# A two-layer graph network on one core: last pass by pairs of chunks, four places for early incidence chunks

## The chip, the core and the metric

One core of one Trainium2 chip. The metric is the device time of one execution in microseconds, as the median of a few runs. The profiled execution is one more run, with a time of its own. TensorE does the matrix products, VectorE (DVE) and ScalarE (ACT) the elementwise work, POOL (GpSimd) and SP (SyncE) issue transfers here.

## What is computed

Cut to what matters; x is 4096 x 256, adj is 4096 x 4096, all in float32:

```python
def gc_layer(x, adj, W):
    return jnp.concatenate([x, adj @ x], axis=1) @ W
h = jnp.maximum(layernorm(x), 0)
h = relu(gc_layer(h, adj, W1)); h = relu(gc_layer(h, adj, W2))
x = x + h
h = jnp.maximum(layernorm(x), 0)
head = (adj > 0).astype(f32)
head = head / jnp.maximum(jnp.sqrt(jnp.sum(head * head, -1, keepdims=True)), 1e-12)
inc = adj + head
return x + (inc @ h) / jnp.sum(inc, -1, keepdims=True)
```

## The kernel before

**Passes, blocks, chunks.** adj is read three times: pass GRAPH_1, pass GRAPH_2, pass HYPER. A pass has 8 blocks (NB) of 512 columns of the result, a block 16 chunks (NC). A chunk is 128 x 1024 numbers of the transposed adj, 0.5 MB, two tiles of 128 rows of the contraction. Block q of 0 to 23 belongs to pass q // 8; chunk n is chunk c = n % 16 of block n // 16.

**A product in three.** Each float32 product is made of three rounded ones (`three`, L1002): high x high, high x low, low x high. So each chunk is split: ScalarE makes `hi` (L623), VectorE then `lo` = raw - hi (L682), and TensorE does 12 matmuls of 512 columns with it (`products`, L1079), accumulating into one of two PSUM halves of `main`. The other factor g, split into `g_hi` and `g_lo` too, stays in SBUF for a whole pass. In passes 0 and 1 the part h @ W is added by `times_wa` after chunks 4 and 9.

**Rings.** Raw chunks arrive in 4 slots (RING) in the first two passes and 8 (HYPER_RING) in the last; `hi` has 4 slots (HI_RING), `lo` 2 and 4. ScalarE makes hi n only when chunk n-4 is done; VectorE makes lo n in the first two passes when chunk n-2 is done. SP loads chunk n+4 once chunk n has been split and otherwise used.

**First pass, beside the products.** VectorE counts the positive numbers of each chunk (`count_chunk`, L740) for the norms of the incidence rows, ahead of the low part. After a block: ScalarE takes h into h_new at c = 1 (TAKE), TensorE multiplies it by WB at c = 3 (MAKE) into `made`, ScalarE makes g_hi of it after its high part at c = 7 (SPLIT_MADE_HI), VectorE makes g_lo at c = 5 (SPLIT_MADE). ScalarE is that far ahead of VectorE in its own program. ScalarE also adds up the first half of adj's rows (`sum_early`, L601), in 64 pieces that arrive in `nat` and `xblk`.

**Second pass.** With the norms known, an incidence chunk is raw + (raw > 0) * norm: a step and a sum on VectorE. 67 of the 128 chunks (MADE) are made here, ahead of the last pass, into one of two places, `acc` and `made_more`, and stored to `inc_mem` by SP right after the load that takes the raw slot (`make_chunk`, L768: step, low part, sum; L343). A step waits until the last store out of its place has landed. After a block: VectorE takes x at c = 1, TensorE turns it at c = 3, then come LN statistics (c = 5), root, rstd (c = 7), the norm on ScalarE and its split (c = 9).

**Last pass.** Made chunks are loaded from inc_mem. Of the other 61, VectorE does step (`step`, L796) and sum (`add`, L812), three chunks ahead (AHEAD), for 53; for 8 (ADDED) it does the step, and a DMA of POOL with accumulate adds it to the raw slot (`add_chunk`, L488). ScalarE waits for that DMA in its order. ScalarE sums the other half of the rows in 32 pieces of 1 MB (`sum_late`, L607), two in flight. After a block VectorE scales and adds the result (`after_hyper`, at c = 9).

**Order of the work.** Each engine's program is written out by hand, with semaphores. An engine works strictly in its order: a waiting instruction holds all behind it. POOL's queue in the first pass has load of h, store of h_new, wait for that store, load of h.

## Time and profile before

| | us |
|---|---|
| median of 3 runs | 1245.19 |
| lowest, highest | 1242.85, 1246.03 |
| profiled execution, its own time | 1249.75 |
| its span, first to last instruction | 1248.0 |
| TensorE busy (95% of the span) | 1180.1 |
| VectorE busy (80%) | 1003.2 |
| ScalarE busy (48%) | 599.7 |
| granted clock of TensorE, mean | 0.983 |

The busy time of TensorE counts matmuls that are pipelined and overlap, so 95% is the share of the time in which some matmul ran. DMA moved 370.66 MB, a mean of 297 GB/s.

### The profile page before, as it was taken

To read this page: it belongs to the slowest core of one execution; us is meant where nothing else is said; L and a number is where in the kernel's file an instruction comes from. 1 tells how busy PE (TensorE), PEld (TensorE's weight loads), DVE (VectorE), ACT (ScalarE), POOL (GpSimd) and SP (SyncE) were. 2 spreads that over 40 slices of the span, in tenths; PEclk is the share of its full clock that TensorE was granted. 3 is DMA by queue.
4 is the path that set the end of the run, shared out by engine and by line. 5 is a ranking of instruction groups with operands and counts; after the bars stand their busy time and mean duration, and the time that the engine had idled before them with its cause. 6 is when DMAs were issued, how large, how long until landed. Compare 5 with 4: busy or idle time off the path is not lost.

```text
span 1248.0 us, 15141 instructions
## 1 busy us (share of the span) xinstructions
PE 1180.1 (95%) x5349; PEld 975.7 (78%) x5349; DVE 1003.2 (80%) x1087; ACT 599.7 (48%) x714; POOL 66.9 (5%) x120
## 2 busy tenths in 40 slices
PE   4999999999999998999899999996999999898998
PEld 4888888888888886887787787785777787677887
DVE  6978878878878776987888788896787886777886
ACT  5655656556556532433243343343565564555432
POOL 1000000000000000000010000000000000000000
PEclk9999999999999998999999999998999999999999
DMA  8668987978879868898798888889899999989871
GB/s 335 227 230 287 335 325 271 351 289 321 318 266 346 312 208 295 289 317 289 262 317 293 293 299 307 304 282 326 293 361 336 360 367 336 331 319 314 268 234 69
DMA packets 99386, 370.66 MB, mean 297 GB/s; under 512 B 10928, under 2 KB 10992, under 8 KB 95216
## 3 DMA queue, kind: packets, MB, share of 16 engines
q1 hardware_dynamic: 84512, 316.71, 70.1%
q0 software_dynamic: 14800, 52.99, 13.8%
q8 instruction: 43, 0.70, 0.2%
q14 instruction: 31, 0.25, 0.1%
HBM read 305.14 MB, written 60.33 MB: 293 GB/s over the span
## 4 chain that ended last, share of the span: by engine, by line
PE 73%; DMA 10%; DVE 9%; issue 4%; ACT 2%; SPq 0%; DVEq 0%; POOL 0%; ACTq 0%
PE main L1003 23%; PE main L1005 23%; PE main L1004 23%; DMA inc_mem<-made_more 3%; DMA inc_mem<-acc 3%; DVE lo L682 3%; DMA raw<-step_added 2%; ACT hi L623 1%; PE made L1003 1%; PE made L1005 1%; PE made L1004 1%; DVE lo_more L682 1%; DMA h_mem<-h_new 1%; DVE acc L788 1%; DVE made_more L788 1%
## 5 line engine op out<-in xcount | busy, mean ns | idle before, releaser
L1003 PE MATMUL main<-hi,g_hi 128*128 128x512 f32 x1536 | 608.8, 396 | 47.3 <-DVE lo L682 35.9
L1004 PE MATMUL main<-hi,g_lo 128*128 128x512 f32 x1536 | 603.1, 393 | 0.0
L1005 PE MATMUL main<-lo,g_hi 128*128 128x512 f32 x1280 | 503.0, 393 | 0.0
L623 ACT ACTIVATE hi<-raw 128x1024 fp32r<-128x1024 f32 x320 | 330.6, 1053 | 294.2 <-DMA raw<-adj_t 195.2
L682 DVE TENSOR_TENSOR lo<-raw,hi 128x1024 fp32r<-128x1024 f32 x288 | 351.7, 1222 | 104.3 <-PE main L1005 52.8
L1003 PEld LDWEIGHTS main<-hi,g_hi 128*128 128x128 f32 x1536 | 291.9, 190 | 119.3 <-ACT hi L623 32.0
L1004 PEld LDWEIGHTS main<-hi,g_lo 128*128 128x128 f32 x1536 | 292.0, 190 | 58.9
L1005 PEld LDWEIGHTS main<-lo,g_hi 128*128 128x128 f32 x1280 | 242.9, 190 | 51.6
L750 DVE SCALAR_TENSOR_TENSOR acc<-raw,acc 128x1024 f32<-128x1024 f32 x120 | 146.1, 1217 | 0.7
L1005 PE MATMUL main<-lo_more,g_hi 128*128 128x512 f32 x256 | 100.4, 392 | 0.0
L610 ACT ACTIVATE rows_late<-rows_late 128x2048 f32<-128x2048 f32 x32 | 61.3, 1917 | 67.4 <-DMA rows_late<-adj_rows 67.4
L623 ACT ACTIVATE hi<-raw_more 128x1024 fp32r<-128x1024 f32 x64 | 66.0, 1052 | 37.2 <-PE main L1005 33.4
L682 DVE TENSOR_TENSOR lo_more<-raw,hi 128x1024 fp32r<-128x1024 f32 x32 | 38.8, 1220 | 22.5 <-ACT hi L623 21.3
L1005 PEld LDWEIGHTS main<-lo_more,g_hi 128*128 128x128 f32 x256 | 48.4, 189 | 10.4
L604 ACT ACTIVATE xblk<-xblk 128x1024 f32<-128x1024 f32 x32 | 33.9, 1060 | 46.9 <-DMA xblk<-adj_rows 46.9
L407 POOL DMA_DIRECT2D h_old<-h_mem x32 | 17.2, 536 | 719.3 <-PE main L1005 667.9
L604 ACT ACTIVATE nat<-nat 128x1024 f32<-128x1024 f32 x32 | 33.9, 1059 | 38.0 <-DMA nat<-adj_rows 38.0
L784 DVE SCALAR_TENSOR_TENSOR acc<-raw,rn_row 128x1024 f32<-128x1024 f32 x30 | 36.5, 1218 | 12.7 <-DMA inc_mem<-acc 12.7
L682 DVE TENSOR_TENSOR lo_more<-raw_more,hi 128x1024 fp32r<-128x1024 f32 x32 | 38.9, 1220 | 9.6 <-ACT hi L623 9.6
L784 DVE SCALAR_TENSOR_TENSOR made_more<-raw,rn_row 128x1024 f32<-128x1024 f32 x29 | 35.3, 1218 | 11.6 <-DMA inc_mem<-made_more 11.6
L682 DVE TENSOR_TENSOR lo<-raw_more,hi 128x1024 fp32r<-128x1024 f32 x32 | 38.9, 1219 | 5.1 <-ACT hi L623 5.1
L788 DVE TENSOR_TENSOR acc<-raw,acc 128x1024 f32<-128x1024 f32 x35 | 42.6, 1218 | 0.0
(125 smaller groups left out, 826.3 us busy)
## 6 DMA issues: line engine op xcount, KB each, us to landing
raw<-adj_t SPq DMA_DIRECT2D x287, 512.0 KB, 5.6
rows_late<-adj_rows SPq DMA_DIRECT2D x32, 1024.0 KB, 9.5
inc_mem<-acc SPq DMA_DIRECT2D x35, 512.0 KB, 6.4
raw_more<-inc_mem SPq DMA_DIRECT2D x34, 512.0 KB, 7.1
raw<-inc_mem SPq DMA_DIRECT2D x33, 512.0 KB, 5.4
h_old<-h_mem POOLq DMA_DIRECT2D x32, 512.0 KB, 5.7
nat<-adj_rows SPq DMA_DIRECT2D x32, 512.0 KB, 6.1
xblk<-adj_rows SPq DMA_DIRECT2D x32, 512.0 KB, 6.2
```

What stands on the lines that cost most here:

```text
L407: pool.dma_start(h_old[:, :, :].bitcast(f32), h_mem[layer_of(q), q % NB, k, :, :, :]).then_inc(h_loaded, 16)
L604: nc.scalar.activation(rows_early[j % 2], rows_early[j % 2], ACT.Copy, accum_out=early_sums[:, tile, part:part + 1]).then_inc(rows_used, 1)
L610: nc.scalar.activation(rows_late[:, j % 2, :], rows_late[:, j % 2, :], ACT.Copy, accum_out=late_sums[:, tile, part:part + 1]).then_inc(row ...
L623: nc.scalar.activation(hi_at(n), raw_at(n), ACT.Copy).then_inc(hi_ready, 1)
L682: return nc.vector.tensor_tensor(dest, value, high.bitcast(f32), ALU.subtract)
L750: ins = nc.vector.scalar_tensor_tensor(out=acc[:, :], in0=raw_at(n), scalar=0.0, in1=acc[:, :], op0=ALU.is_gt, op1=ALU.add)
L784: nc.vector.scalar_tensor_tensor(out=wide(place), in0=wide(raw_at(n)), scalar=0.0, in1=scale_of(q), op0=ALU.is_gt, op1=ALU.mult).then_inc( ...
L788: nc.vector.tensor_tensor(place, raw_at(n), place, ALU.add).then_inc(made_ready, 1)
L1003: nc.tensor.matmul(dest, stationary[HI], moving[HI], start=start, stop=False)
L1004: nc.tensor.matmul(dest, stationary[LO], moving[HI], start=False, stop=False)
L1005: return nc.tensor.matmul(dest, stationary[HI], moving[LO], start=False, stop=stop)
```

## The change

- **Last pass by pairs.** Chunks are taken two at a time, 64 pairs in an order of their own (PAIRS): high part, low part, step and sum are one instruction each over 128 x 2048. Raw slots are 6 pairs, hi 3 pairs, lo 2 pairs, the step has one place. Pair i + 1 is summed and pair i + 2 stepped ahead of low part i. There are no DMA adds any more: VectorE does all sums. Pair 0 is split chunk by chunk.
- **Second pass.** MADE has 62 chunks: every even one in six blocks, eight in block 8, six in block 15. They have four places (acc, made_1 to made_3). VectorE's order in a chunk is low part, sum of the chunk before, step of this one (`make_step`, `make_sum`), where it was step, low part, sum. TensorE turns x at c = 2, statistics at 4, rstd at 6, norm at 7 and 8.
- **Rings.** RING is 5, HI_RING 3, LO_RING 2.
- **Rows.** The late rows come in 64 pieces of 0.5 MB, four in flight.
- **POOL.** h_new is stored before the load of h that waits for TensorE, and the wait for the store is moved to the loads of the next pass.
- **LN.** rstd's steps have a semaphore of their own.
- The start of the last pass: first sums of x one pair after another (take at pair 0, turn after pair 1, statistics at 2, rstd at 3, norm at 4, split at 5).

```diff
-RING, HYPER_RING = 4, 8
-HI_RING = 4
-LO_RING, HYPER_LO_RING = 2, 4
+RING, HI_RING, LO_RING = 5, 3, 2
-MADE = [(0, 3, 6, 8, 9, 11, 12, 14)] + [(0, 2, 4, 6, 8, 10, 12, 14), (0, 2, 4, 5, 7, 9, 11, 13, 14)] * 3
-MADE += [(0, 2, 4, 6, 8, 10, 12, 14)]
-ADDED = [10] + [9, 10] * 3 + [9]
+EVEN = ((0, 2), (4, 6), (8, 10), (12, 14))
+ODD = ((1, 3), (5, 7), (9, 11), (13, 15))
+ALTERNATE = tuple(pair for both in zip(EVEN, ODD) for pair in both)
+PAIRS = [((0, 2), (4, 6), (8, 9), (1, 3), (10, 12), (5, 7), (11, 13), (14, 15))]
+PAIRS += [ALTERNATE] * 6
+PAIRS += [ALTERNATE[:6] + ((12, 13), (14, 15))]
+MADE_PAIRS = [(0, 1, 2, 4)] + [(0, 2, 4, 6)] * 6 + [(0, 2, 4)]
+PAIR_RING, HI_PAIRS, LO_PAIRS = 6, 3, 2
+PLACES = 4
-STATS, ROOT, RSTD, NORM, SPLIT_NORM = 5, 5, 7, 9, 9
+TURN, STATS, ROOT, RSTD, NORM, SPLIT_NORM = 2, 4, 5, 6, 7, 9
...
-        made_place = [acc[:, :], made_more[:, :]]
+        made_place = [acc[:, :], made_1[:, :], made_2[:, :], made_3[:, :]]
...
+            for i in range(4):
+                load_pair(i)
+            for i in range(4, NB * NP):
+                load_pair(i)
+                while late < PIECES and (late < LATE_RING or late_at(late - LATE_RING) + 6 <= i):
                     load_late_rows(late)
...
             for q in range(1, NB):
+                store_h(q)
                 load_h(q, 1)
-                store_h(q)
                 load_h(q + 1, 0)
...
-            def add_chunk(n):
-                b = n // NC % NB
-                pool.wait_ge(step_done, steps(n))
-                pool.dma_start(raw_at(n), step_added[:, b % ADD_RING, :], accum_op=ALU.add
-                               ).then_inc(inc_added[b % ADD_RING], 16)
...
+            def split_pair(i):
+                if pair_made(i):
+                    act.wait_ge(pair_full[i % PAIR_RING], 16 * pair_loads(i))
+                else:
+                    act.wait_ge(inc_ready, steps(i))
...
+                act.wait_ge(chunk_done, max(2 * CHUNKS, first(i - HI_PAIRS) + 2))
+                nc.scalar.activation(hi_pair(i), pair_at(i), ACT.Copy).then_inc(hi_ready, 2)
...
+            for q in range(1, 2 * NB):
                 for c in range(NC):
                     n = q * NC + c
+                    if q < NB and c:
+                        count_chunk(n)
+                    split_chunk(n)
...
+                    if is_made(n - 1):
+                        make_sum(n - 1)
+                    if is_made(n):
+                        make_step(n)
...
+            for i in range(NB * NP):
+                b, j = i // NP, i % NP
+                if i and i + 1 < NB * NP and not pair_made(i + 1):
+                    add(i + 1)
+                if i and i + 2 < NB * NP and not pair_made(i + 2):
+                    step(i + 2)
+                split_pair(i)
...
+                if b and j == FINISH:
+                    after_hyper(2 * NB + b)
```

How instructions move on VectorE, in two places. First, the second pass around a made chunk and its successor, before; acc and made_more are the two places:

```order
L784 SCALAR_TENSOR_TENSOR acc<-raw,rn_row 128x1024
L682 TENSOR_TENSOR lo<-raw,hi 128x1024
L788 TENSOR_TENSOR acc<-raw,acc 128x1024
L682 TENSOR_TENSOR lo<-raw,hi 128x1024
L784 SCALAR_TENSOR_TENSOR made_more<-raw,rn_row 128x1024
```

And the second pass of the change, with places made_2 and made_3:

```order
L725 TENSOR_TENSOR lo<-raw,hi 128x1024
L831 SCALAR_TENSOR_TENSOR made_2<-raw,rn_row 128x1024
L725 TENSOR_TENSOR lo<-raw,hi 128x1024
L838 TENSOR_TENSOR made_2<-raw,made_2 128x1024
L725 TENSOR_TENSOR g_lo0<-nat,g_hi0 128x1024
L725 TENSOR_TENSOR lo<-raw,hi 128x1024
L831 SCALAR_TENSOR_TENSOR made_3<-raw,rn_row 128x1024
```

The step stood ahead of its chunk's low part and now stands behind it; the sum stands behind the low part of the next chunk.

Second, the end of the second pass and the start of the last, before (the last chunks' low parts, then steps and sums of the last pass ahead of its first low part):

```order
L682 TENSOR_TENSOR lo<-raw,hi 128x1024
L809 SCALAR_TENSOR_TENSOR acc<-raw,rn_row 128x1024
L814 TENSOR_TENSOR raw<-raw,acc 128x1024
L809 SCALAR_TENSOR_TENSOR acc<-raw,rn_row 128x1024
L814 TENSOR_TENSOR raw<-raw,acc 128x1024
L682 TENSOR_TENSOR lo<-raw,hi 128x1024
```

And of the change (raw_first, raw_last and raw hold pairs, hi_last and lo_last are further pairs of hi and lo):

```order
L725 TENSOR_TENSOR lo<-raw,hi 128x1024 x4
L725 TENSOR_TENSOR lo<-raw_first,hi 128x1024 x2
L885 SCALAR_TENSOR_TENSOR xblk<-main,xblk 128x1024
L851 SCALAR_TENSOR_TENSOR step<-raw,rn_row 128x2048
L725 TENSOR_TENSOR lo_last<-raw_first,hi_last 128x2048
L856 TENSOR_TENSOR raw<-raw,step 128x2048
L725 TENSOR_TENSOR lo<-raw,hi_last 128x2048
L733 BN_STATS stats<-made 128x6 x4
```

Both low parts of pair 0 now come ahead of the take of x and of the first step; steps and sums cover two chunks.

## Rows read from the trace of the kernel before

**Rows 1.** The page, costliest groups: count | busy us, mean ns | idle before us, releaser.
```profile
L1003 PE MATMUL main<-hi,g_hi 128*128 128x512 f32 x1536 | 608.8, 396 | 47.3 <-DVE lo L682 35.9
```

**Rows 2.** Windows: stretches of blocks 3, 8, 10, 11, 12, 14, 15, 16, 17-21, 18, 22.
```profile
core 0: us, PE busy (x) PEld busy (x) DVE busy (x) ACT busy (x) POOL busy (x), PEclk, DMA share, GB/s
148.26:197.82 49.56, 49.56 (x233) 41.55 (x232) 39.83 (x36) 27.95 (x38) 2.00 (x3) 1.00 0.86 316
446.67:504.37 57.70, 52.19 (x234) 42.71 (x232) 39.95 (x41) 18.88 (x21) 3.06 (x5) 0.94 0.78 259
551.85:608.88 57.03, 50.95 (x214) 41.20 (x213) 45.13 (x57) 20.78 (x23) 2.64 (x5) 0.94 0.84 280
608.88:656.15 47.27, 47.27 (x215) 39.14 (x213) 42.52 (x50) 18.95 (x22) 3.17 (x6) 1.00 0.88 300
656.15:711.75 55.60, 50.62 (x214) 41.02 (x212) 44.54 (x52) 20.79 (x23) 2.64 (x5) 0.94 0.86 294
758.88:812.85 53.97, 49.41 (x214) 40.02 (x212) 44.43 (x53) 20.18 (x23) 2.64 (x5) 0.97 0.84 291
812.85:869.90 57.05, 47.55 (x214) 38.89 (x212) 44.77 (x53) 19.83 (x22) 2.66 (x5) 0.96 0.89 304
869.90:918.90 49.00, 47.84 (x200) 38.40 (x201) 41.71 (x50) 27.57 (x31) 3.06 (x5) 0.95 0.87 316
918.90:1156.65 237.75, 222.66 (x962) 180.41 (x961) 186.22 (x167) 133.27 (x136) 15.77 (x26) 0.99 0.94 339
966.00:1010.67 44.67, 44.09 (x194) 35.89 (x192) 35.96 (x32) 28.09 (x30) 3.04 (x5) 1.00 0.99 370
1156.65:1200.31 43.66, 43.66 (x194) 36.06 (x193) 38.38 (x38) 17.14 (x17) 3.07 (x5) 1.00 0.81 258
```

**Rows 3.** Waits of VectorE: us in total, times, longest.
```profile
DVE acc L784 <- DMA inc_mem<-acc: 14.7, 7, 4.0
DVE made_more L784 <- DMA inc_mem<-made_more: 14.3, 9, 2.9
DVE made_more L784 <- DMA h_mem<-h_new: 6.8, 1, 6.8
DVE acc L809 <- DMA inc_mem<-acc: 7.1, 1, 7.1
```

**Rows 4.** Waits of ScalarE, and its row sum from the page.
```profile
ACT xblk L604 <- DMA xblk<-adj_rows: 46.9, 25, 6.4
ACT nat L604 <- DMA nat<-adj_rows: 38.0, 24, 5.9
ACT hi L623 <- DMA raw<-step_added: 30.3, 6, 9.9
...
L610 ACT ACTIVATE rows_late<-rows_late 128x2048 f32<-128x2048 f32 x32 | 61.3, 1917 | 67.4 <-DMA rows_late<-adj_rows 67.4
```

**Rows 5.** Timeline of ScalarE in block 3: start us, us.
```profile
212.64 1.01 ACT L535 ACTIVATE g_hi<-made 128x1024 fp32r<-128x1024 f32 x1
215.01 1.06 ACT L623 ACTIVATE hi<-raw 128x1024 fp32r<-128x1024 f32 x1 [1.35 <-PE main L1005]
```

**Rows 6.** Timeline of VectorE in block 3, and in block 10.
```profile
213.69 1.22 DVE L682 TENSOR_TENSOR g_lo<-made,g_hi 128x1024 fp32r<-128x1024 f32 x1 [3.09 <-ACT g_hi L535]
214.83 1.21 DVE L750 SCALAR_TENSOR_TENSOR acc<-raw,acc 128x1024 f32<-128x1024 f32 x1
...
568.57 1.42 DVE L690 BATCH_NORM_STATS2 stats<-made 128x6 f32<-128x256 f32 x4
570.51 0.16 DVE L703 TENSOR_SCALAR nmean<-mv 128x4 f32<-128x4 f32 x1
```

**Rows 7.** Timeline of TensorE: first product of chunk 6 of block 3.
```profile
218.83 0.39 PE L1003 MATMUL main<-hi,g_hi 128*128 128x512 f32 x1
```

**Rows 8.** Groups of VectorE by form.
```profile
L759 DVE TENSOR_TENSOR count_fold<-acc 128x512 fp32r<-128x512 f32 x8 | 5.5, 684 | 0.0
```

**Rows 9.** The page, DMA issues: count, KB each, us to landing.
```profile
rows_late<-adj_rows SPq DMA_DIRECT2D x32, 1024.0 KB, 9.5
```

More of the change, by code:

```diff
@@ L265, in made_slot, with pair_loads, made_before, made_number @@
+        def pair_loads(i):
+            return 2 * (i // PAIR_RING + 1)
+        def is_made(n):
+            return CHUNKS <= n < 2 * CHUNKS and n % NC in MADE[n // NC % NB]
+        def made_before(b):
+            return sum(len(MADE[a]) for a in range(b))
+        def made_number(b, c):
+            return made_before(b) + MADE[b].index(c)
         def made_slot(k):
-            return 0 if k < 2 else k % 2
+            return k % 2 if k < 4 else (k - 2) % PLACES
         def made_uses(k):
@@ L270, in made_uses, with place_uses @@
             return sum(made_slot(a) == made_slot(k) for a in range(k + 1))
-        MADE_ALL = sum(len(m) for m in MADE)
-        def is_added(n):
-            return n % NC == ADDED[n // NC % NB]
-        def steps(n):
-            return sum(not is_made(a) for a in range(2 * CHUNKS, n + 1))
-        def sums(n):
-            return sum(not is_made(a) and not is_added(a) for a in range(2 * CHUNKS, n + 1))
-        def step_at(n):
-            b = n // NC % NB
-            if is_added(n):
-                return step_added[:, b % ADD_RING, :]
-            if n < 2 * CHUNKS + STEP_ALONE or sums(n) % 2:
-                return acc[:, :]
-            return step_more[:, :]
+        def place_uses(place):
+            return sum(made_slot(a) == place for a in range(MADE_ALL))
@@ L293, in row_scale, with pair_made, steps @@
+        def pair_made(i):
+            return i % NP in MADE_PAIRS[i // NP]
+        def steps(i):
+            return sum(not pair_made(a) for a in range(i + 1))
         def row_scale(q):
@@ L670, in _ @@
                         take_row(3, row_late)
-                    if (q, c) == (2 * NB + 3, 8):
-                        take_row(4, row_late)
-                    if (q, c) == (2 * NB + 6, 8):
-                        take_row(5, row_late)
+            for i in range(NB * NP):
+                split_pair(i)
+                if i == LAST_ROOT:
+                    ln_root(NB + LN_HEAD, IT)
+                if i == LAST_NORM:
+                    for part in range(2):
+                        norm_x(2 * NB, part)
+                    g_hi_of_x(2 * NB)
+                while late < PIECES and late_at(late) <= i and i:
+                    sum_late(late)
+                    late += 1
+                if i == 3 * NP + 4:
+                    take_row(4, row_late)
+                if i == 6 * NP + 4:
+                    take_row(5, row_late)
         @block.vector
```

554 lines of the change are left out of this document (291 added, 263 removed).

## Prediction

> **What bounds the kernel now.** The first view is the page, with a span of 1248.0 us, and in it the costliest group: TensorE sat idle 47.3 us before the first matmul of a triple, nearly all of it waiting for VectorE's low part [rows 1]. TensorE is the bound, and what can be won is its idle time and what follows from it. The windows [rows 2] cut the span into blocks (block q is block q mod 8 of pass q div 8, 16 chunks each, cut at the start of the block's first product). A block of the first pass without a stall takes 49.56 us and is busy for all of it, one of the second 47.27, one of the last 43.66 (2.73 us a chunk). Everything above these is loss: block 8 8.1 us, blocks 10, 12 and 14 9.8, 8.3 and 6.7, block 15 9.8, block 16 4.5 (its floor has 0.8 us of transposes more), blocks 17 to 21 together 237.75 - 5 x 43.66 = 19.5. That is 67 us. Part of it is the granted clock: its mean is 0.94 to 0.97 in blocks 8, 10, 12, 14, 15 and 16, where part of the time was at 1.2 instead of 2.4 GHz after TensorE had stood idle, and 1.00 in block 11 and in the first pass.
>
> Whose wait is it? In the second pass VectorE's waits show it [rows 3]: 14.7 and 14.3 us for the store of an early incidence chunk to free one of only two places, 6.8 us once for a store of h, and 7.1 us once, at the start of the last pass, for the last store out of acc. Each stands ahead of a low part that TensorE needs, since the step comes before the low part. In the last pass ScalarE waits 30.3 us in six pieces for the DMA add [rows 4], with all later high parts queued behind it. The first pass has nothing to win: TensorE hardly idles there.
>
> **Second pass (blocks 8 to 15).** Low part first takes the store wait out from ahead of TensorE's need, and four places make the wait itself go: a place comes round every 8 chunks, 22 us, against some 5 between two uses of a place today. Nine made chunks a block become eight, alternating, as in block 11, which has no stall today. VectorE's load for two chunks is 2 low parts, 1 step, 1 sum, 4 x 1.14 = 4.6 us (1.14 from the starts 213.69 and 214.83 in [rows 6]) of 5.4, so nothing new is late. Load of the next raw chunk: the sum now comes a chunk later, the ring has one slot more, so a load is issued as many chunks ahead as before; cost 0. I take 47.3 us for blocks 10, 12, 14 and 15: gain 9.7 + 8.3 + 6.7 + 9.75 = 34.4. Block 8 also loses the wait for h, since POOL stores h before it waits for TensorE; a burst of other transfers stays there, which may cost between 0 and all of the 8.1 us; nearest to it is block 11 with nearly the same traffic and no stall, so I leave 1.5, and 0.6 for what comes next: gain 6.0.
>
> **First pass (blocks 1 to 8): a new wait.** HI_RING goes from 4 to 3. ScalarE's high part n now needs chunk n-3 done instead of n-4. In chunk 5 of each block VectorE waits for g_hi, which ScalarE makes only after the high part of chunk 7. Today that is free: high part 7 and g_hi end at 213.65, g_lo starts at 213.69, after an idle 3.09 us that hides it [rows 5, 6]. With three slots high part 7 needs chunk 4 done, what high part 8 waits for today: it starts at 215.01, after 1.35 us of idle time caused by TensorE. Then g_hi 0.95 later ends at 216.97; VectorE does g_lo (1.14), the count of chunk 6 (1.14), low part 6 (1.23): ready at 220.5. TensorE wants it at 218.83 [rows 7]. Stall 1.7 us, in blocks 1 to 7: +11.9 us. In block 8 no count lies between: 0.6, counted above. Its ends: 0 if some of that order has slack that I miss, 3.4 if every stall also delays the row sums once.
>
> **Last pass.** The DMA adds go: 8 transfers, and 8 times the wait. VectorE does the adds itself, but in pairs: 128x512 takes 684 ns [rows 8], 128x1024 about 1.22 us, so 0.535 us per 512 columns, and 128x2048 about 2.29, with starts 2.20 apart (1.14 + 1.07). Two pairs cost 2 low parts, 1 step, 1 sum: 8.8 us of 10.9. The result of a block adds 2.3 and is absorbed in two pairs. So the steady state holds, VectorE at about 86%. The starts don't. At the start of the pass (chunk 255 done = 0) VectorE has the second half of low part 0, the take of x, step 3 and low part 1 ahead of TensorE's 5.45: 1.15 + 1.15 + 2.2 + 2.3 = 6.8, stall 1.35. Then ScalarE: behind high part 1 stand the sums of three row pieces, issued only once chunk 255 is done, behind 1 MB of chunks. Row pieces of 1 MB land in 9.5 us [rows 9]; I take 10 for the third half-size one, its sum ends at 11.2, high part 2 (1.9 us, as the 128x2048 row sum [rows 4]) at 13.1, low part 2 at 15.3 against 13.05: 2.3. Next come LN statistics (568.57 to 570.67, 2.1 us [rows 6]) and four unmade pairs nearly in a row, each with a step and a sum: VectorE needs 2.1 + 4.4 = 6.5 where TensorE needs 5.45 (1.0), then 1.0 of rstd and 6.6 (2.2), then 6.6 (1.15), then 0.1. Together 8.1 us over a floor of 44.5: block 16 takes 52.6, a loss of 3.6 against 49.00. The last block has three unmade pairs in a row at its end behind the previous result; the same count gives 1.5 us. The wait that the transition had in block 15 is gone, since the first step now comes after low part 0 and waits for no store.
>
> Blocks 17 to 21 lose 19.5 us now. The adds cause most of it, but DMA is also near its end: share 0.94 and 339 GB/s over the five blocks [rows 2], and 0.99 with 370 GB/s in block 18, the fastest. At TensorE's floor the same work without adds has 218.3 us. Share 0.94 of 237.75 is 223.5 us of transfer; five adds of 0.5 MB take off at least 5 x 0.524 MB at 370 GB/s = 7 us, at most twice that as an add also reads its target: 209.5 to 216.5, 0.96 to 0.99 of 218.3. It just fits. Six pairs in raw slots are loaded some three pairs, 16 us, ahead of use. I leave 3 us: 221.3 us, gain 16.5. Bounds: 0 left, or all that DMA needs above 0.96 of it, 7.5, and with waits of the row sums 10 more. The row pieces are halved, 64 for 32; bytes are equal, so I count them in this range.
>
> **A rule against this.** The rows show the row pieces landing in 9.5 us for 1 MB [rows 9] while many others were in flight. The Trainium skill's page DMA: Bandwidth & Descriptors (Anatomy of one DMA) puts a transfer at about 2.0 us fixed plus bytes over 436e3, so that twice as many pieces pay the fixed part twice; 32 x 2.0 = 64 us if they ran one by one would make the sum 1269. The trace does not bear that out: the share of 0.94 needs overlapped transfers.
>
> **Sum**, against the profiled execution's 1249.75: first pass +11.9, block 8 -6.0, blocks 10, 12, 14, 15 -34.4, block 16 +3.6, blocks 17 to 21 -16.5, block 22 0 (43.66 is the floor), block 23 +1.5. That is -39.9, 1209.9. The median of the runs is 1245.19, 4.6 lower, so the forecast is 1205. The change of the LN semaphores and of the memory layout costs nothing: the same instructions in the same places, covered by TensorE.
>
> **Rivals**, all for the median.
> 1. *The shorter ring is free.* If high part 7 and g_hi are early enough all the same, +12 goes: 1193. For: 3.09 us of idle time before g_lo. Against: the row at 215.01 says that TensorE released it.
> 2. *Transfers bound the last pass.* Blocks 17 to 21 keep 10 us more, block 16 some 3 more: 1218. For: share 0.99 in block 18. Against: adds are gone, the ring is deeper.
> 3. *The stall only changes its name.* In the second pass ScalarE waits for raw loads too; if each gone store wait becomes a wait for a raw chunk, blocks 8, 10, 12, 14 and 15 keep half of their 42.5: about 1226. Against: block 11 has two places, four slots, eight made chunks, and no stall.
> 4. *Slower: row sums starve the high parts of the first pass.* ScalarE waits 46.9 + 38.0 = 84.9 us for row pieces there [rows 4], with four slots of high parts to cover it. With three, what of it exceeds the cover goes to TensorE. All of it: 1205 + 85 = 1290. It makes the kernel slower as soon as about 40 of the 85 us come through. Against: row loads are tied to raw loads and so are issued one chunk earlier with five slots.
>
> **Chances.** Forecast 0.50, rival 1 0.17, rival 2 0.18, rival 3 0.09, rival 4 0.06. The range 1187 to 1227 takes in rivals 1 to 3 with a few us of their own for the unknown costs. A measurement here can tell about 0.3% (3.7 us) from no change. Faster than that: all but rival 4 and a part of rival 3's tail, 0.92; within it 0.03; slower 0.05.
>
> **What the new profile would show.** Right: no wait of VectorE for a store of inc_mem; blocks 10, 12, 14, 15 at 47.3 us; in blocks 1 to 7 one idle of about 1.7 us before chunk 6, VectorE's wait before g_lo at about 6 us; block 16 at 52 to 53; blocks 17 to 21 near 44.3 each with the DMA share above 0.95. Wrong: blocks 1 to 7 still at 49.56 (rival 1), waits for rows_late or raw in blocks 17 to 21 that TensorE feels (2), waits for raw loads in the second pass (3), first-pass blocks above 52 (4). The point I trust least is block 16.

## The result, and the profile after

| | before | after |
|---|---|---|
| median of the runs on the same chip, us | 1245.36 (4 runs) | 1208.14 (4 runs) |
| lowest, highest | 1242.85, 1246.03 | 1207.70, 1210.91 |
| profiled execution, its own time | 1249.75 | 1210.91 |
| its span | 1248.0 | 1209.1 |
| granted clock of TensorE, mean | 0.983 | 0.994 |

The change makes the kernel faster: the ratio is 0.9709, with a 95% interval of 0.969 to 0.9729. The forecast was 1205, 3 us less.

First the windows, cut as in [rows 2], here of blocks 3, 8, 10, 11, 12, 15, 16, 17 to 21 and 23:

```profile
core 0: us, PE busy (x) PEld busy (x) DVE busy (x) ACT busy (x) POOL busy (x), PEclk, DMA share, GB/s
201.61:253.09 51.48, 49.82 (x233) 41.46 (x232) 39.64 (x36) 29.24 (x39) 2.00 (x3) 1.00 0.83 299
459.35:509.70 50.35, 49.83 (x233) 41.49 (x232) 40.52 (x40) 19.10 (x20) 3.08 (x5) 1.00 0.86 302
556.99:604.16 47.17, 47.17 (x214) 39.12 (x212) 42.71 (x55) 19.86 (x22) 2.67 (x5) 1.00 0.91 316
604.16:651.45 47.29, 47.29 (x215) 39.14 (x214) 42.30 (x51) 20.00 (x23) 3.14 (x6) 1.00 0.93 318
651.45:698.61 47.16, 47.16 (x213) 39.12 (x212) 42.27 (x50) 19.85 (x22) 2.67 (x5) 1.00 0.91 319
792.91:840.04 47.13, 47.13 (x213) 39.12 (x212) 36.58 (x45) 19.85 (x22) 2.66 (x5) 1.00 0.94 338
840.04:895.92 55.88, 48.79 (x202) 38.92 (x200) 48.46 (x38) 35.10 (x43) 2.13 (x4) 0.94 0.96 366
895.92:1113.67 217.75, 217.75 (x962) 180.20 (x961) 191.19 (x94) 129.47 (x141) 11.21 (x21) 1.00 0.95 351
1157.34:1205.14 47.80, 45.53 (x193) 36.93 (x191) 34.91 (x18) 11.52 (x6) 1.60 (x3) 0.96 0.16 60
```

Blocks 10, 12 and 15 have come down from 57.03, 55.60 and 57.05 to the 47.1 to 47.2 of a block without a stall. Blocks 17 to 21 take 217.75 us, 43.55 each, with TensorE busy for all of it; before, they took 237.75. Block 3 has become longer, 51.48 for 49.56, and of its time TensorE idles 1.66 us. Block 16 has too, 55.88 for 49.00, and block 23, 47.80, is 4.1 us longer than before.

Term by term, against the profiled execution of before (block lengths are the distances of the first products' starts):

| | forecast | measured | before, after |
|---|---|---|---|
| blocks 1 to 7 | +11.9 | +12.9 | 348.0, 360.9 |
| block 8 | -6.0 | -7.35 | 57.70, 50.35 |
| blocks 10, 12, 14, 15 | -34.4 | -35.0 | 223.65, 188.64 |
| blocks 9, 11, 13 | 0 | -0.2 | 141.9, 141.7 |
| block 16 | +3.6 | +6.9 | 49.00, 55.87 |
| blocks 17 to 21 | -16.5 | -20.0 | 237.75, 217.75 |
| block 22 | 0 | 0.0 | 43.66, 43.67 |
| block 23 | +1.5 | +4.1 | 43.68, 47.80 |
| sum | -39.9 | -38.8 (of the executions' own times) | |

So the sum is closer than its terms, and that part of the agreement is luck: blocks 16 and 23 came out 3.3 and 2.6 us dearer, the first pass 1.0, and three other terms gained 5.4 us more than forecast.

The page's costliest groups, the waits of VectorE, and those of ScalarE (us in total, times, longest) answer to [rows 1, 3, 4]:

```profile
L1061 PE MATMUL main<-hi,g_hi 128*128 128x512 f32 x1200 | 470.1, 392 | 12.2 <-DVE lo L725 12.2
L1061 PE MATMUL main<-hi_last,g_hi 128*128 128x512 f32 x336 | 133.3, 397 | 9.4 <-DVE lo_last L725 5.7
L637 ACT ACTIVATE rows_late<-rows_late 128x1024 f32<-128x1024 f32 x64 | 66.9, 1047 | 16.5 <-DMA rows_late<-adj_rows 16.2
rows_late<-adj_rows SPq DMA_DIRECT2D x64, 512.0 KB, 7.9
```

```profile
DVE g_lo L725 <- ACT g_hi L555: 56.8, 11, 6.5
DVE lo L725 <- ACT hi_last L658: 5.9, 1, 5.9
```

```profile
ACT rows_late L637 <- DMA rows_late<-adj_rows: 16.2, 12, 6.8
```

TensorE's idle time before these triples is 12.2 + 9.4 = 21.6 us where it was 47.3; the page has them in two groups now, by the tile of the high part. No wait of VectorE for a store out of inc_mem's places or of h is left in its list. The wait for g_hi is the one that the shorter ring made. ScalarE waits 16.2 us for late row pieces, where it waited 67.4 [rows 4], and the wait for the DMA add is gone. A piece of 0.5 MB lands in 7.9 us, where 1 MB took 9.5 [rows 9]. The Trainium skill's page DMA: Bandwidth & Descriptors (section Anatomy of one DMA) states about 2.0 us fixed plus bytes over 436e3 for a transfer on POOL's path. SP issues these pieces, and the trace doesn't agree with an estimate by that formula: 3.2 us for 0.5 MB, 1.2 less than for 1 MB, where 7.9 us, 1.6 less, was measured. The 1269 us of the prediction, with every fixed part paid in turn, are ruled out by the 1208 measured.

**The stall of the first pass**, in block 3, on ScalarE and on VectorE (start us, us, in brackets the idle time before it and what ended it):

```profile
218.77 1.06 ACT L644 ACTIVATE hi<-raw 128x1024 fp32r<-128x1024 f32 x1 [2.18 <-PE main L1063]
219.74 1.01 ACT L555 ACTIVATE g_hi<-made 128x1024 fp32r<-128x1024 f32 x1
```

```profile
220.78 1.22 DVE L725 TENSOR_TENSOR g_lo<-made,g_hi 128x1024 fp32r<-128x1024 f32 x1 [6.41 <-ACT g_hi L555]
221.92 1.22 DVE L792 SCALAR_TENSOR_TENSOR acc<-raw,acc 128x1024 f32<-128x1024 f32 x1
```

High part 7 waits 2.18 us for TensorE, g_hi comes behind it, and g_lo starts 6.41 us after VectorE ran out of work, with the count of chunk 6 and its low part behind. In [rows 5, 6] g_lo came before TensorE needed anything of what stands behind it. From chunk 5 to chunk 6 it is 4.54 us in place of 2.72, a stall of 1.82 where 1.7 was forecast, in each of seven blocks.

**The start of the last pass** (block 16 begins at 840.04), on VectorE and on ScalarE:

```profile
841.39 1.22 DVE L885 SCALAR_TENSOR_TENSOR xblk<-main,xblk 128x1024 f32<-128x1024 f32 x1
843.35 2.29 DVE L851 SCALAR_TENSOR_TENSOR step<-raw,rn_row 128x2048 f32<-128x2048 f32 x1 [0.75 <-DMA raw<-adj_t]
845.56 2.28 DVE L725 TENSOR_TENSOR lo_last<-raw_first,hi_last 128x2048 fp32r<-128x2048 f32 x1
847.76 2.28 DVE L856 TENSOR_TENSOR raw<-raw,step 128x2048 f32<-128x2048 f32 x1
855.92 2.29 DVE L725 TENSOR_TENSOR lo<-raw,hi_last 128x2048 fp32r<-128x2048 f32 x1 [5.87 <-ACT hi_last L658]
```

```profile
852.83 1.06 ACT L637 ACTIVATE rows_late<-rows_late 128x1024 f32<-128x1024 f32 x1 [0.43 <-DMA rows_late<-adj_rows]
853.89 1.90 ACT L658 ACTIVATE hi_last<-raw 128x2048 fp32r<-128x2048 f32 x1
```

Low part 1 (845.56) has the step of pair 3 ahead of it, which waited 0.75 us for its raw pair: TensorE stood 2.51 us. High part 2 (853.89) has three row sums ahead of it, the last of them at 852.83, and VectorE waits 5.87 us for it: TensorE stood 2.42 us. Then 1.62 us before pair 4 and 1.30 before pair 5. That is 7.85 us of stalls before pairs 1, 2, 4 and 5, where the prediction counted 8.1. The rest is in the clock, as three short windows show (PEclk is the granted clock):

```profile
848.97:852.38 3.41, 3.41 (x9) 2.67 (x8) 1.07 (x1) 2.28 (x4) 0.00 (x0) 0.50 1.02 418
859.21:862.62 3.41, 3.41 (x10) 2.66 (x9) 3.34 (x10) 2.19 (x4) 0.00 (x0) 0.50 1.03 408
1186.89:1190.30 3.41, 3.33 (x8) 2.68 (x9) 3.41 (x2) 1.19 (x1) 0.00 (x0) 0.50 0.07 29
```

Behind each of the two longest stalls of block 16, and behind one of 2.43 us in block 23, TensorE works 3.4 us at 1.2 in place of 2.4 GHz. The chunks run there take 4.4 us for 2.72, so each costs 1.6 to 1.7 us more.

### The profile page after: what moved, and what is told of

It is laid out like the page before. It is cut to its first block, busy times and chain, and to the rows that moved or that the text cites. A ratio compares the mean times of both kernels' runs of the same rounds, so it can differ in the third digit from the quotient of the medians.

```text
span 1209.1 us, 14796 instructions
## 1 busy us (share of the span) xinstructions
PE 1166.1 (96%) x5349; PEld 969.7 (80%) x5349; DVE 1002.4 (83%) x966; ACT 601.8 (50%) x715; POOL 59.6 (5%) x112
## 3 DMA queue, kind: packets, MB, share of 16 engines
HBM read 305.14 MB, written 57.70 MB: 300 GB/s over the span
## 4 chain that ended last, share of the span: by engine, by line
PE 89%; DVE 5%; issue 2%; ACT 2%; DMA 1%; SPq 0%; DVEq 0%; ACTq 0%
PE main L1061 29%; PE main L1063 28%; PE main L1062 28%; DVE lo L725 1%; DMA rows_late<-adj_rows 1%; PE made L1063 1%; PE made L1061 1%; PE made L1062 1%; DVE lo_last L725 1%; DVE acc L792 1%; ACT hi L644 1%; PE turned L1078 1%; ACT g_hi L555 1%; DVE stats L733 1%; PE made L1131 1%
## 5 line engine op out<-in xcount | busy, mean ns | idle before, releaser
L1061 PE MATMUL main<-hi,g_hi 128*128 128x512 f32 x1200 | 470.1, 392 | 12.2 <-DVE lo L725 12.2
L1062 PE MATMUL main<-hi,g_lo 128*128 128x512 f32 x1200 | 467.1, 389 | 0.0
L1061 PEld LDWEIGHTS main<-hi,g_hi 128*128 128x128 f32 x1200 | 225.3, 188 | 62.1 <-ACT hi L644 14.5
L1062 PEld LDWEIGHTS main<-hi,g_lo 128*128 128x128 f32 x1200 | 225.4, 188 | 45.4
L1061 PE MATMUL main<-hi_last,g_hi 128*128 128x512 f32 x336 | 133.3, 397 | 9.4 <-DVE lo_last L725 5.7
L1062 PE MATMUL main<-hi_last,g_lo 128*128 128x512 f32 x336 | 132.8, 395 | 0.0
L1063 PE MATMUL main<-lo_last,g_hi 128*128 128x512 f32 x256 | 100.8, 394 | 0.0
L1061 PEld LDWEIGHTS main<-hi_last,g_hi 128*128 128x128 f32 x336 | 64.3, 191 | 24.7 <-issue 11.1
L637 ACT ACTIVATE rows_late<-rows_late 128x1024 f32<-128x1024 f32 x64 | 66.9, 1047 | 16.5 <-DMA rows_late<-adj_rows 16.2
L1062 PEld LDWEIGHTS main<-hi_last,g_lo 128*128 128x128 f32 x336 | 64.2, 191 | 13.3
```

Of the source, the lines that this page charges most:

```text
L637: nc.scalar.activation(rows, rows, ACT.Copy, accum_out=late_sums[:, tile, part:part + 1]).then_inc(rows_used, 1)
L1061: nc.tensor.matmul(dest, stationary[HI], moving[HI], start=start, stop=False)
L1062: nc.tensor.matmul(dest, stationary[LO], moving[HI], start=False, stop=False)
L1063: return nc.tensor.matmul(dest, stationary[HI], moving[LO], start=False, stop=stop)
```

## The experiments

Each ratio is to the kernel before on the same chip, with its 95% interval; it is estimated from the runs themselves and is not quite the quotient of the medians. Blocks are timed in the profiled execution.

**1. The ring of high parts.** The change, with g_hi made after high part 6:

```diff
-TAKE, MAKE, SPLIT_MADE_HI, SPLIT_MADE = 1, 3, 7, 5
+TAKE, MAKE, SPLIT_MADE_HI, SPLIT_MADE = 1, 3, 6, 5
```

> The changed kernel, with one number altered: ScalarE makes g_hi of a first-pass block right after the high part of chunk 6, not 7. Theory (three hi slots make the high part of chunk 7, and g_hi behind it, wait for chunk 4): high part 6 needs chunk 3 only, g_hi is ready before VectorE asks for it at chunk 5's end or nearly, the idle time of about 1.8 us before chunk 6 goes from blocks 1 to 7 (51.5 to 49.6 us each) and 0.7 us from block 8; in all about 13.5 us less than the changed kernel, near 1194.5. Rival (row sums or the later raw loads make ScalarE late): blocks 1 to 7 stay at 51 us or more.

Measured: 1194.71 us, ratio 0.9609 (0.9578 to 0.964). The window of block 3, and g_lo in it:

```profile
196.33:245.90 49.57, 49.57 (x234) 41.54 (x233) 39.84 (x36) 29.25 (x39) 2.01 (x3) 1.00 0.89 307
```

```profile
211.70 1.23 DVE L725 TENSOR_TENSOR g_lo<-made,g_hi 128x1024 fp32r<-128x1024 f32 x1 [2.66 <-ACT g_hi L555]
```

The block takes 49.57 us again; g_lo waits 2.66 us, near the 3.09 of [rows 6], and that is hidden. One number gives back 13.4 us by the medians, 12.4 by the ratios. And the reverse, the kernel before with the short ring alone:

```diff
-HI_RING = 4
+HI_RING = 3
```

> The kernel before with HI_RING = 3 and nothing else. Theory: blocks 1 to 7 rise from 49.6 to 51.5 us each and block 8 a little, 13 to 14 us in all; the second pass hardly moves since its high parts wait for raw loads anyway. Time about 1259, up to 1265 if the last pass, where four slots fed four lo slots, loses too. Rival (the first-pass loss comes from another part of the change, as five raw slots or the order on POOL): 1245, blocks 1 to 7 at 49.6.

Measured: 1253.66 us, ratio 1.0101 (1.0072 to 1.013). Blocks 1 to 7 take 51.5 us each, chunk 6 comes 4.54 us after chunk 5, the same as in the change. The two runs together show that the ring and the place of g_hi make this stall, and nothing else of the change does. The median is 12.0 us above that of before, and these blocks take 12.7 us more than in the trace of before. The other blocks of this kernel vary much: its runs lie between 1246.0 and 1260.2 us, and in the profiled one, the fastest, they lost 16 us less than in the trace of before.

**2. The row sums at the start of the last pass.** The change, with the late rows three pairs later:

```diff
 def late_at(j):
-    return (49 * j) // PIECES
+    return 3 + (45 * j) // PIECES
```

> The changed kernel with the late row sums spread over pairs 3 to 47 instead of 0 to 48. Theory: ScalarE's high part of pair 2 no longer stands behind three row pieces that land 9 us and more after the start of the pass, so the stall of 2.4 us before pair 2 goes, with it the 1.7 us at 1.2 GHz behind it; block 16 falls from 55.9 to about 51.5, blocks 17 to 21 stay at 43.5. Time about 1204. Rival (the stall before pair 2 is VectorE's, or the denser row pieces starve later blocks): block 16 stays above 54, or blocks 17 to 21 rise above 43.7.

Measured: 1208.24 us, ratio 0.9721 (0.9683 to 0.9758), no gain: block 16 takes 56.01 us. Two rows of VectorE in it say why:

```profile
844.36 2.29 DVE L851 SCALAR_TENSOR_TENSOR step<-raw,rn_row 128x2048 f32<-128x2048 f32 x1 [1.58 <-DMA raw<-adj_t]
858.41 1.43 DVE L733 BATCH_NORM_STATS2 stats<-made 128x6 f32<-128x256 f32 x4 [5.15 <-PE made L1131]
```

High part 2 came early and the stall before pair 2 was nearly gone. But the step of pair 3 now waited 1.58 us for its raw pair, the stall before pair 1 grew to 3.3 us, and TensorE worked 6.8 us at half clock behind it; the turned x, which VectorE waits for at 858.41, came later with it. The cause that was named was real, and taking it away alone bought nothing.

**3. The result in the last block.** The change, with the result of block 22 taken at pair 1:

```diff
-                if b and j == FINISH:
+                if b and j == (1 if b == NB - 1 else FINISH):
```

> The changed kernel, but in the last block VectorE scales and adds the previous result after pair 1 instead of pair 4. Theory: the stall of 2.4 us before chunk 10 of block 23 is VectorE's backlog of three unmade pairs in a row on top of these 2.4 us; spread over the slack of pairs 1 to 4 it vanishes, and with it the stretch at 1.2 GHz: block 23 falls from 47.8 to about 43.7, time about 1204. Rival (the clock stretch or the three pairs alone make the loss): block 23 above 46, or a new wait for x or the degrees, whose loads then are due three pairs earlier.

Measured: 1205.69 us, ratio 0.9699 (0.9655 to 0.9742), where 1204 was expected. Block 23 takes 44.13 us with 0.36 of stall, for 47.80. Block 16, untouched, took 55.99, with 4.5 us before pair 2 and 0.4 in place of the 1.6 before pair 4: its stalls move about between executions, and their sum does less (7.85 us in the change, 8.7 here).

**4. What took the 35 us out of the second pass: places or order?** Two kernels, each with half of that part of the change. Two places:

```diff
-PLACES = 4
+PLACES = 2
...
-            return k % 2 if k < 4 else (k - 2) % PLACES
+            return k % 2
...
-                    for place in (1, 2):
+                    for place in (1,):
```

> The change with two places for early incidence chunks in place of four; the order (low part, sum of the chunk before, step) stays. It asks which part of the change took the 35 us out of blocks 10, 12, 14 and 15. Theory: the order does it, since a step that waits now has its chunk's low part ahead of it, and eight alternating made chunks leave 4 chunks (11 us) between two uses of a place: blocks 10 to 15 stay at 47.2 us, VectorE may wait some us in all for stores out of inc_mem but TensorE does not feel it, and the median is 1206 to 1211. Rival: the number of places does it; then a wait for a store of 1 to 4 us comes back and delays the next low part, and blocks 10, 12 and 14 take 49 to 53 us each, the median 1214 to 1230.

And four places with the step first:

```diff
                         count_chunk(n)
+                    if is_made(n):
+                        make_step(n)
                     split_chunk(n)
...
-                    if is_made(n):
-                        make_step(n)
```

> The change with its four places, but the step of a made chunk ahead of its low part again, as before. The other half of the question. Theory: with four places no step waits for a store, so the order costs nothing in steady state: blocks 10 to 15 at 47.2 to 47.5 us, at most 1 us more at the start of the second pass or where statistics fall together with a step, and the median is 1207 to 1212. Rival: the order matters by itself, since the step holds up every second low part by 1.14 us: blocks 10, 12 and 14 take 48 us or more each, the median 1213 or more. If both this run and the one with two places stay at 47.2, either part alone is enough.

Measured: 1214.21 us, ratio 0.9761 (0.9735 to 0.9786), and 1215.05, ratio 0.9769 (0.9743 to 0.9795). Block 10 with two places, then blocks 10 and 12 with the step first:

```profile
560.16:607.33 47.17, 47.17 (x213) 39.12 (x212) 43.11 (x56) 19.84 (x22) 2.67 (x5) 1.00 0.91 318
```

```profile
559.78:607.91 48.13, 47.58 (x213) 38.88 (x212) 42.66 (x56) 20.08 (x22) 2.67 (x5) 1.00 0.91 313
655.63:703.56 47.93, 47.42 (x214) 39.04 (x212) 42.06 (x50) 20.08 (x22) 2.67 (x5) 1.00 0.92 309
```

With two places, blocks 9 to 15 are the same to 0.02 us as with four. What four places are worth is in block 8, which takes 54.61 us: chunks 8, 9 and 10 are all made there, a step waits 2.46 us for a store out of acc, and half-clock time follows. With the step first, blocks 9 to 15 take 0.4 to 1.0 us more each and block 8 1.9. So neither is needed for most of the 35 us: over blocks 8 to 15 the four places are worth 4.3 us and the low part first 6.9, by the ratios 6.5 and 7.5, and neither of the expected medians (1206 to 1211, 1207 to 1212) held. Both fell into the rival's range; the rival's blocks of 49 us or more did not come with two places, those of 48 or more nearly did with the step first (48.13, 47.93, 47.94). What both kernels still had in common with the change was the table of made chunks. The kernel before with that alone:

```diff
-MADE = [(0, 3, 6, 8, 9, 11, 12, 14)] + [(0, 2, 4, 6, 8, 10, 12, 14), (0, 2, 4, 5, 7, 9, 11, 13, 14)] * 3
-MADE += [(0, 2, 4, 6, 8, 10, 12, 14)]
+MADE = [(0, 3, 6, 8, 9, 11, 12, 14)] + [(0, 2, 4, 6, 8, 10, 12, 14)] * 7
-ADDED = [10] + [9, 10] * 3 + [9]
+ADDED = [10] + [9] * 7
```

> The kernel before with one table changed: blocks 10, 12 and 14 make the eight even chunks ahead of the last pass, as block 11 does, in place of nine in an irregular order. Two places, step first and the DMA adds stay. It asks whether the table alone took the 35 us. Theory: two made chunks next to each other (4, 5 and 13, 14) were what waited for the store of a place, so blocks 10, 12 and 14 take 47.1 to 47.5 us (57.0, 55.6, 54.0 now), VectorE's waits for stores out of inc_mem fall from 36 us to 15 or less, block 15 keeps its 56 to 57, and the three chunks more that the last pass has to make cost it at most 3 us: the median is 1219 to 1225. Rival: the step ahead of the low part is what stalls; then these blocks keep 50 us or more each and the median is 1232 or more.

Measured: 1220.08 us, ratio 0.9815 (0.9789 to 0.9842), the median as expected. Blocks 10, 12, 14 and 15:

```profile
550.33:597.49 47.16, 47.16 (x213) 39.12 (x212) 42.80 (x55) 19.97 (x22) 2.65 (x5) 1.00 0.94 325
644.76:692.27 47.51, 47.33 (x213) 38.96 (x212) 41.45 (x50) 20.04 (x23) 2.65 (x5) 1.00 0.94 323
739.73:787.85 48.12, 47.32 (x213) 38.96 (x212) 41.78 (x51) 19.76 (x23) 2.65 (x5) 1.00 0.92 317
787.85:839.14 51.29, 47.70 (x213) 38.90 (x213) 45.44 (x53) 20.88 (x23) 2.67 (x5) 1.00 0.86 298
```

Three entries in a table, and blocks 10, 12 and 14 are at 47.16, 47.51 and 48.12 us, 23.8 less than before, with two places, the step first and the DMA adds all kept. In the trace of before their stalls stand before chunks 6 and 14, each right behind two neighbours of the old table (4, 5 and 13, 14). The new table has no neighbours and also one chunk fewer in each block; the two were not separated. Block 15 lost 5.8 us as well, which was not expected: three made chunks fewer change which place the last store leaves from, and the wait of 7.1 us for it [rows 3] is gone; a raw chunk is waited for there, 1.4 us.

**5. What took 20 us out of blocks 17 to 21: the DMA adds or the pairs?** The kernel before, with VectorE doing the eight sums, chunk by chunk:

```diff
         def is_added(n):
-            return n % NC == ADDED[n // NC % NB]
+            return False
...
-                add_chunk(q * NC + ADDED[b])
```

> The kernel before, with VectorE doing the sums of the eight chunks that a DMA adds there; chunk by chunk as before, no pairs. Theory: ScalarE's 30.3 us of waits for the DMA add make the loss of blocks 17 to 21 (19.5 us), so these take 44.5 us each or less, together 218 to 225 in place of 237.75, and the median is 1229 to 1235; VectorE has one sum of 1.14 us more in a block, which it has room for. Rival: transfers (share 0.94) or VectorE's work chunk by chunk make it, and the blocks keep 46 us or more, together 230 to 238, the median 1238 or more; then it is the pairs and the deeper ring that gained the 20 us.

Measured: 1222.78 us, ratio 0.9841 (0.9804 to 0.9879), below the 1229 to 1235 expected. Blocks 15, 16 and 17 to 21:

```profile
814.79:871.12 56.33, 47.58 (x214) 38.88 (x212) 44.78 (x53) 19.96 (x22) 2.66 (x5) 0.96 0.88 309
871.12:920.04 48.92, 47.76 (x201) 38.87 (x201) 43.97 (x52) 27.79 (x31) 2.13 (x4) 0.94 0.84 311
920.04:1137.77 217.73, 217.73 (x962) 180.20 (x961) 190.98 (x171) 134.85 (x136) 11.21 (x21) 1.00 0.97 360
```

Blocks 17 to 21 take 217.73 us: what the pairs take, 217.75. Taking the adds away is enough for all of the gain there. The DMA share is 0.97, or 211 us of transfer, for 223.5 before: a DMA add of 0.5 MB cost about 2.5 us of the 16 engines' time, 1.4 to 2.8 being the bounds in the forecast. This kernel's block 23 takes 43.68 us against 47.80 with pairs, so at the end of the pass the pairs cost 4.1 us in the change. Its block 16 takes 48.92 against 55.88, but that is not a price of pairs: here the first steps and sums of the last pass stand ahead of its first low part, and TensorE waits for them at the end of block 15, 8.9 us. Blocks 15 and 16 together take 105.25 us here and 103.0 in the change.

**6. The orders mended together.** The change with g_hi after high part 6, the late rows later, the result early in the last block, and:

```diff
-                if i and i + 2 < NB * NP and not pair_made(i + 2):
+                if i > 1 and i + 2 < NB * NP and not pair_made(i + 2):
                     step(i + 2)
                 split_pair(i)
+                if i == 1:
+                    step(3)
```

> The change with the orders mended that the runs so far point to: ScalarE makes g_hi after high part 6 in place of 7; the result of the block before comes at pair 1 of the last block; the late rows begin three pairs later; and, new, VectorE's third step of the last pass comes after the low part of pair 1 in place of ahead of it, so that its wait for the raw pair does not hold up that low part. Theory: block 16 loses its stalls before pairs 1 and 2 and the half-clock stretch behind them, and takes 48 to 51 us (56 before this), the last block 44, blocks 1 to 7 49.6: the median is 1183 to 1189. Rival: in block 16 VectorE's work only bunches up later (statistics, then four pairs with a step and a sum each), so that the stall moves to pairs 3 to 5 and block 16 keeps 53 us or more: 1190 to 1194.

Measured: 1188.6 us, ratio 0.9555 (0.9529 to 0.958). Block 16 takes 52.07 us, above the 48 to 51 expected and below the rival's 53. Its stalls before pairs 1 and 2 are gone, and one of 3.67 us has come before pair 3:

```profile
840.46 2.29 DVE L851 SCALAR_TENSOR_TENSOR step<-raw_last,rn_row 128x2048 f32<-128x2048 f32 x1 [2.21 <-DMA raw_last<-adj_t]
842.67 2.28 DVE L725 TENSOR_TENSOR lo_last<-raw,hi 128x2048 fp32r<-128x2048 f32 x1
```

It is the same form once more: the step of pair 5 waits 2.21 us for its raw pair, and low part 3 stands behind it. So that step was moved too:

```diff
-                if i > 1 and i + 2 < NB * NP and not pair_made(i + 2):
+                if i > 3 and i + 2 < NB * NP and not pair_made(i + 2):
                     step(i + 2)
                 split_pair(i)
-                if i == 1:
-                    step(3)
+                if i in (1, 3):
+                    step(i + 2)
```

> The run with the orders together, and in it one step more moved: the step of pair 5, which waited 2.2 us there for its raw pair ahead of low part 3, comes after low part 3. Theory: the stall of 3.6 us before pair 3 goes, and the 1.7 us at 1.2 GHz behind it too; up to 1 us of it comes back before pair 4, since VectorE is behind by then: block 16 47 to 49 us (52.07), the median 1182 to 1186. Rival: low part 3 was late for VectorE's load, not for that wait, and the stall moves to pair 4 in full with its half-clock stretch: block 16 at 51 us or more, the median 1187 to 1190.

Measured: 1186.76 us, ratio 0.9552 (0.9526 to 0.9577). Block 16, and VectorE in it:

```profile
824.23:873.98 49.75, 45.06 (x201) 36.63 (x200) 47.45 (x38) 30.05 (x34) 2.13 (x4) 1.00 0.97 367
```

```profile
843.58 2.28 DVE L856 TENSOR_TENSOR raw_last<-raw_last,step 128x2048 f32<-128x2048 f32 x1
845.99 2.29 DVE L851 SCALAR_TENSOR_TENSOR step<-raw_first,rn_row 128x2048 f32<-128x2048 f32 x1
848.20 2.28 DVE L725 TENSOR_TENSOR lo<-raw_last,hi_last 128x2048 fp32r<-128x2048 f32 x1
```

The stall moved to pair 4 in full, 3.72 us, as the rival had it, but the clock stayed at 1.00. Block 16 is 2.3 us shorter; 1.7 of them are the half-clock price that this one execution did not pay, and only some 0.6 are the order's. The block lies between what was expected and the rival. No transfer is waited for now; the sum of pair 5 and the step of pair 6 stand ahead of low part 4. The last run put low part 4 ahead of both:

```diff
-                if i and i + 1 < NB * NP and not pair_made(i + 1):
+                if i and i != 4 and i + 1 < NB * NP and not pair_made(i + 1):
                     add(i + 1)
-                if i > 3 and i + 2 < NB * NP and not pair_made(i + 2):
+                if i > 5 and i + 2 < NB * NP and not pair_made(i + 2):
                     step(i + 2)
                 split_pair(i)
-                if i in (1, 3):
+                if i == 4:
+                    add(5)
+                if i in (1, 3, 4, 5):
                     step(i + 2)
```

> The run with the step of pair 5 later, and in it the low part of pair 4 ahead of the sum of pair 5 and the step of pair 6, and the step of pair 7 behind low part 5. In the run before this one TensorE's only stall of block 16 over 0.4 us was 3.7 us before pair 4, with the sum and the step (4.6 us) ahead of that low part and no transfer waited for. Theory: it was only the order; the stall before pair 4 goes, about 1 us each comes back before pairs 5 and 6, as ScalarE gets the sum of pair 5 2.2 us later: block 16 takes 47.5 to 49 us (49.75), the median 1184.5 to 1187. Rival: VectorE is simply behind in work by 3 to 4 us there, and the whole stall moves on to pair 5: block 16 at 49.5 us or more, the median 1186 to 1189. The medians may not tell these apart; the block's length does.

Measured: 1186.65 us, ratio 0.9557 (0.9529 to 0.9585). Block 16:

```profile
825.46:875.37 49.91, 46.57 (x202) 37.89 (x201) 48.55 (x38) 30.74 (x35) 2.13 (x4) 0.97 0.98 370
```

It takes 49.91 us: the stall before pair 4 went and one of 3.07 us stands before pair 5, with half-clock time behind. The rival held. VectorE is busy for 48.55 of the 49.91 us, and what is left of block 16 is its work and no longer its order. The three kernels of this experiment are the fastest of the study, 1.6% under the change by the ratios (0.9555, 0.9552, 0.9557), and can't be told from each other by them.

**7. What are the pairs worth?** The kernel before with single chunks, and with what the other runs had shown to matter: no DMA adds, an alternating table, the low part first, h of block 8 stored before the load that waits for TensorE:

```diff
+MADE = [(0, 3, 6, 8, 10, 12, 14)] + [(0, 2, 4, 6, 8, 10, 12, 14)] * 6
+MADE += [(0, 2, 4, 6, 8, 10, 12)]
...
+            store_h(NB)
             load_h(NB, 1)
             load_x_cols(0)
-            store_h(NB)
...
                 place = made_place[made_slot(k)]
+                split_chunk(n)
...
-                split_chunk(n)
                 dve.wait_ge(made_step, k + 1)
```

> The kernel before, chunk by chunk in the last pass, without DMA adds, with 62 made chunks that alternate (seven in blocks 8 and 15), the low part of a made chunk ahead of its step, and h of block 8 stored ahead of the load that waits for TensorE; two places, four slots of hi, no pairs. It asks what the pairs are worth. Theory: nothing; the gain of the last pass came from taking away the DMA adds, and pairs only made its start and end coarser. Then blocks 1 to 7 take 49.6, block 8 at most 52, blocks 9 to 15 47.2 (15 up to 52), block 16 49, blocks 17 to 23 43.5 to 43.7 each, and the median is 1178 to 1188. Rival: single chunks overload VectorE in the last pass (3.4 us for an unmade chunk against 2.72), so that with three sums more than in the run without adds blocks 17 to 23 lose 1 us or more each, the median 1190 or more.

Measured: 1200.07 us, ratio 0.9662 (0.9634 to 0.969), outside the 1178 to 1188 expected and in the rival's range. Blocks 8, 10, 15, 16 and 17 to 21, and VectorE at the end of block 15:

```profile
444.52:494.07 49.55, 49.55 (x234) 41.57 (x233) 38.42 (x38) 18.88 (x20) 3.08 (x5) 1.00 0.86 288
541.83:591.50 49.67, 47.94 (x214) 38.81 (x212) 43.00 (x55) 20.45 (x23) 2.65 (x5) 1.00 0.89 304
784.90:838.71 53.81, 47.55 (x213) 38.81 (x212) 43.62 (x52) 20.92 (x23) 2.67 (x5) 0.97 0.86 306
838.71:887.75 49.04, 47.05 (x201) 37.84 (x202) 45.77 (x54) 27.46 (x31) 2.14 (x4) 0.96 0.88 326
887.75:1105.83 218.08, 217.98 (x963) 180.12 (x962) 196.94 (x176) 135.47 (x136) 11.24 (x21) 1.00 0.96 361
```

```profile
832.33 1.23 DVE L808 SCALAR_TENSOR_TENSOR acc<-raw,rn_row 128x1024 f32<-128x1024 f32 x1 [4.06 <-DMA raw<-adj_t]
837.35 1.22 DVE L681 TENSOR_TENSOR lo<-raw,hi 128x1024 fp32r<-128x1024 f32 x1
```

The last pass, blocks 16 to 23, takes 354.5 us, against 365.1 in the change and 355.3 in the run with the step of pair 5 later. Blocks 17 to 21 take 218.08 us, 0.3 more than with pairs. So single chunks don't overload VectorE as the rival had it, and in the middle of the pass pairs are worth next to nothing. Block 8 is at 49.55 with two places: the wait of 6.8 us for the store of h [rows 3] is gone, and its made chunks no longer stand side by side; the two were changed together. What this kernel lacks against the change lies ahead of that. Blocks 10, 12 and 14 lose 1.8 to 2.5 us each (ScalarE waits up to 5.7 us for a raw chunk, with four slots); they take 148.0 us, where the same two places and four slots took 142.8 with the step first (experiment 4), so that the low part first is worth something only with the fifth slot, or with what else the change has. And block 15 ends with a stall of 6.4 us before the first product of the last pass: that step waits 4.06 us for its raw chunk, and a sum, a step and a sum more stand ahead of the low part at 837.35. This stall belongs to the start of the last pass, so that the whole start, blocks 15 and 16, takes 102.85 us here, 103.0 in the change and 96.9 in the run with the step of pair 5 later. The change has two low parts ahead of its first step, a slot of raw more, and pairs. Which of these saves the stall was not tried, so what pairs are worth at the start stays open.

## Why the prediction was right, and where it was not

- **First pass, a new wait: right.** 1.7 us forecast, 1.82 measured, seven times; experiment 1 shows the cause from both sides. Rival 1 (the ring is free) and rival 4 (row sums starve the high parts) did not come; none of blocks 1 to 7 was over 51.7 us.
- **Second pass: the amount right, the reason incomplete.** -34.4 forecast, -35.0 measured. The prediction credited four places and the low part first, and named the eight alternating chunks only beside them. Experiment 4 shows that the table alone is enough for 23.8 us in blocks 10, 12 and 14, with nothing else changed there (the chunk with the DMA add moves from 10 to 9, in the last pass), and for 5.8 in block 15. No run has the old table with four places and the low part first, so whether these would have done the same without the table, as the prediction reasoned, is not shown. Its "some 5" us between two uses of a place is a misreading: by the old table a place was taken again after three or four chunks, so the 22 us are to be set against 8 to 11. The view that said so was [rows 2]: block 11, with two places and the step first, already ran at 47.27. Rival 3, that the store wait would only change its name, failed in the change, and showed itself in part in experiment 7, where four slots remained.
- **Block 8: mechanism right, 1.35 us mis-sized.** The 1.5 us left for a burst of transfers did not come; the stall of 0.69 us from the ring did (0.6).
- **Block 16, "Together 8.1 us over a floor of 44.5": the term was mis-sized, for what it left out.** The stalls are 7.85 us. That they come so near is in part luck: before pairs 1 to 5 the prediction had 1.35, 2.3, 1.0, 2.2 and 1.15, the trace has 2.51, 2.42, 0, 1.62 and 1.30, and of the first, 0.75 is a wait for a raw pair that it did not name. The granted clock after them, 3.3 us, was not in the sum, though [rows 2] show 0.94 to 0.97 for every block of before with such stalls and the text names it. Block 23 likewise: 2.43 us of stall for 1.5, and 1.67 of clock that was left out.
- **Blocks 17 to 21, "I leave 3 us": too careful.** Nothing was left, 217.75 us. The transfer time came to 0.95 of that, 207 us, where 209.5 to 216.5 was forecast. The adds account for 12 of the 17 us by which it fell (experiment 5). The rest goes with bytes: rate times time in the rows is 76.4 MB here, and 78.4 in experiment 5. Rival 2 (transfers bound the last pass) did not come, here or in experiment 5.
- **The pairs: a step that did not matter.** The text let the steady state hold by their cheaper instructions. Single chunks hold it too (experiments 5 and 7), and the coarser steps cost 4.1 us in block 23.

Still open: why block 16's stalls fall before different pairs in executions of the same order (2.51 and 2.42 us in one, 4.5 us before pair 2 in another), whether the first low parts, the fifth raw slot or the pairs keep block 15 free of its stall, and what the low part first and four places would do with the old table.

## What to carry to other kernels

Before crediting a mechanism with a gain, look for a stretch of the old profile that lacks the loss, and list all in which it differs: block 11 held an answer to the second pass that needed neither more places nor another order. A wait in an engine that works strictly in order costs what stands behind it, so put first what the bound engine needs next; that was worth 1% in one number (g_hi one place earlier) and some 0.5% more at the ends of the last pass, and it ends where the engine has no idle time left. A sum that counts stalls of TensorE also needs a price for the clock behind them: here 1.6 to 1.7 us behind several stalls of 2.4 to 3.7 us, and nothing behind others of the same length.

## What was unexpected of the hardware

- The same stall of 2.43 us in block 23 was followed by 3.4 us at 1.2 GHz in the change and in the run with two places, and by none in the runs with g_hi earlier, with the late rows later, and with the step first: 47.8 us or 46.2 for the same order there. One of 3.72 us in block 16 was followed by none, one of 3.07 by 3.4 us. The stalls of 1.82 us in the first pass, seven in an execution of every kernel with the short ring and the late g_hi, were followed by none. So the price of one stall is a chance and not a fixed sum: 0 or 1.7 us in these, and 2.5 to 2.9 in experiment 2, where 6.8 us at 1.2 GHz began in the last microsecond of a stall of 3.3 us.
- A DMA add of 0.5 MB kept ScalarE waiting up to 9.9 us [rows 4] and took about 2.5 us of the 16 DMA engines (experiment 5), where VectorE's sum takes 1.22 us and cost nothing, as there was room for it.
